# An attention and mixture-of-experts block on one core: last rotations ahead of the last second layer, gate products moved a batch earlier, routing in twelve pieces, half of one product's split on VectorE

## The chip, the cores and the metric

The kernel runs on one core of a Trainium2 chip. Its time is the device time of an execution in microseconds (us). The kernel before took 405.18 us, the median of three runs (404.32 to 405.48). Five engines work side by side: TensorE (PE), VectorE (DVE), ScalarE (ACT), GpSimd (POOL), and SyncE (SP), which issues DMAs. Each runs its own program in order; they meet only at semaphores.

## The reference, cut to what matters

The input is 4 batches of 512 tokens with 128 features. After a first normalisation, `xn`, the result is `x + attention(xn) + ffn(xn)`:

```
h = layernorm(xn)
lin_out = linear_attention(h@wq_lin, h@wk_lin, h@wv_lin)          # elu + 1 features
win_out = window_attention(h@wq_loc, h@wk_loc, h@wv_loc, rel_bias) # 16 heads of 8, window 65
gate = sigmoid(relu(concat(lin_out, win_out, h) @ wg1 + bg1) @ wg2 + bg2)
attention = (gate * lin_out + (1 - gate) * win_out) @ wo + bo + xn

xf = layernorm(xn);  abel = gelu(xf @ abel_w + abel_b)
logits = xf @ gate_w_moe;  two of 8 experts per token, softmax over the two logits
eo = gelu(xf @ w1[e] + b1[e]) @ w2[e] + b2[e];  moe = weighted sum of the two
nonabel = moe @ (expm(gens[0]) @ expm(gens[1]) @ expm(gens[2]))
g = sigmoid(concat(abel, nonabel) @ mix_w + mix_b)
ffn = xn + abel * (1 - g) + nonabel * g
```

## The kernel before

The program has four stages. After loads and normalisation (to about 60 us of the span) comes the attention, a loop over 32 slots: batch b = 0 to 3, and in each batch eight pairs of heads, p = 0 to 7; n = 8b + p numbers the slots. Then come 15 expert tiles of 512 rows, and at the end the expert rows are read back and mixed.

**A slot of the attention.** TensorE makes the scores of pair n in two halves g = 0, 1 (`scores_for_exp`), and beside them the scores for the maxima of the pair eight slots later (`scores_for_max`). ScalarE takes the exponential of each half twice, into `pe` (f32) and `p1` (f16). What `p1` lost, `p2 = pe - p1`, is made on GpSimd, one instruction of 128x512 for each half. TensorE then multiplies `p1` and `p2` of slot n-1 with the values (`values`); it waits for `p2` half by half. `pe`, `p1` and `p2` have two buffers. VectorE reduces the maxima (`take_max`), sums the products (`take_values`), and does its share of the linear attention (`linear`, one step for each slot but p = 1).

**Beside the slots.** VectorE's `routing` is a generator; each `next(route, None)` runs one piece of it, at the end of a slot, and a `yield` ends a piece. Batches 2 and 3 get their queries and keys during batches 0 and 1: projected on TensorE, rounded on ScalarE, split into three bf16 parts on GpSimd (`left_over_queries`, `low_queries`) and, in batch 0, VectorE (`mid_queries`); then SP copies them into place (`late_queries_out`, `late_keys_out`), and after them the negated maxima (`negmax_in`), for which the first scores of a batch wait. In slots 16 to 29 GpSimd also issues 32 indirect DMAs (`row_to_slot`), which scatter the tokens' rows to their experts' tiles: two at the end of each slot of batch 2, three at the end of slots 24 to 28, one in slot 29. In batch 3 TensorE and VectorE step through the matrix exponential (`expm_step`), and slots 1 to 3 hold the gate's first products (`gate_hidden`, three f32 products of 512 columns), one batch each, in PSUM bank 0, with `gate_relu` behind them on ScalarE.

**The expert tiles.** In step u TensorE does the first layer of tile u, half of the rotation of tile u-2, the second layer of tile u-1, and the other half of the rotation. `rotated(t, j)` takes the sums `yT` of tile t and needs that VectorE has copied the half before it out (`rows_turned`); GpSimd then scatters the half with two indirect DMAs (`expert_rows_out`). The last step with a second layer is u = 15 (`NTILE`). There the second layer of tile 14 stands ahead of both rotations of tile 13.

Of the kernel before, what the change touches and what calls it, by code (L numbers as in the profile page):

```python
# [5 lines left out]
def attention_and_moe_block(nc, x, vecs, rows, w_loc, w_more, rel_t, w_cat, b_cat,  # L6
# [7 lines left out]
    P = 128  # L14
    NB, S, D = x.shape
# [49 lines left out]
    with ctx:  # L65
# [107 lines left out]
        def sg(name, shape, dt):  # L173
# [43 lines left out]
            logit_ps logit_made onehot_made rank_ps rank_taken etab_made order_made slots_made blank_made blanks_out z_in row_out  # L217
# [11 lines left out]
        z_out = [sem(f"z_out{b}") for b in range(NB)]  # L229
# [23 lines left out]
        Z_FIRST = 7  # L253
        ROWS_AT = {n: (2 * (n - 16), 2 * (n - 16) + 1) for n in range(16, 24)}
# [7 lines left out]
        def _(sp):  # L262
# [79 lines left out]
            for b in range(NB):  # L342
                sp.wait_ge(s["z_ready"], TB * (b + 1))
                sp.dma_start(z_rows[b * S:(b + 1) * S, :].rearrange("(t p) d -> p t d", p=P), z_of(b)).then_inc(z_out[b], 16)
            negmax_in(1)
            for b in range(NB):
# [14 lines left out]
                if b == 1:  # L361
                    sp.wait_ge(s["low_made"], 3 * NB)
                    for i in range(NB):
                        sp.wait_ge(z_out[i], 16)
                    staged_rows(0, Z_FIRST)

# [49 lines left out]
        def _(pool):  # L416
# [173 lines left out]
            for n in range(NPAIR * NB):  # L590
# [9 lines left out]
                for g in range(2):  # L600
# [5 lines left out]
                    nc.gpsimd.tensor_tensor(p2[:, n % 2, c], pe[:, n % 2, c], p1[:, n % 2, c], ALU.subtract).then_inc(s["p2_done"], 1)  # L606
# [60 lines left out]
        def _(te):  # L667
# [100 lines left out]
            def values(b, slot):  # L768
# [7 lines left out]
                for i in range(NBLK):  # L776
                    if i % 4 == 0:
                        te.wait_ge(s["p2_done"], 2 * n + i // 4 + 1)
# [64 lines left out]
            def beside_last_batch(p):  # L843
                if 1 <= p <= 3:
                    if p == 1:
                        te.wait_ge(s["oT_done"], NB - 2)
                        te.wait_ge(s["lin_free"], LIN_STEPS * (NB - 1))
                    else:
                        te.wait_ge(s["gh_done"], p - 1)
                    if p == 3:  # L850
                        te.wait_ge(s["oT_done"], NB - 1)
                    gate_hidden(p - 1, 0)
# [75 lines left out]
            for b in range(NB):  # L928
                for p in range(NPAIR):
# [40 lines left out]
                    if i4 == 1 and 2 <= h + 1 < NHALF:  # L970
                        if b == 0:
                            te.wait_ge(s["v32_done"], 5)
                        elif b + 2 < NB:
                            te.wait_ge(s["qk32_done"], 2 * (b + 2) + (1 if j == 0 else 2))
                        negmax_rows(h + 1)
                    if b == 0 and p == 7:
# [107 lines left out]
            for u in range(NTILE + 2):  # L1084
# [25 lines left out]
        def _(act):  # L1110
# [171 lines left out]
            for n in range(NPAIR * NB):  # L1282
                for g in range(2):
# [14 lines left out]
                    if n >= 2:  # L1298
                        act.wait_ge(s["p2_done"], 2 * n - 3 + g)
# [98 lines left out]
        def _(dve):  # L1398
# [127 lines left out]
            def routing():  # L1526
# [7 lines left out]
                for k in range(2):  # L1534
# [3 lines left out]
                    link(V.tensor_tensor(L(4), L(3), L(0), ALU.mult))  # L1538
                    link(V.tensor_reduce(R(2), L(4), AX.X, ALU.min))
# [17 lines left out]
                V.tensor_copy(rank, ps[:, 7, 0:(NT + 1) * E]).then_inc(s["rank_taken"], 1)  # L1557
                yield
# [6 lines left out]
                link(V.tensor_tensor(below, starts.rearrange("p (t e) -> p t e", t=1).broadcast_to((P, E, E)), upto, ALU.mult))  # L1565
                link(V.tensor_reduce(ends, below, AX.X, ALU.add))
# [6 lines left out]
                link(V.tensor_tensor(L(3), rank[:, 0:NT * E].rearrange("p (t e) -> p t e", e=E), row(starts, NT), ALU.add))  # L1573
                link(V.tensor_reduce(tile_e, past, AX.X, ALU.add))
# [376 lines left out]
```

## Time and profile before

| | |
|---|---|
| median of three runs | 405.18 us (404.32 to 405.48) |
| the profiled execution's own time | 404.78 us |
| its span, first to last instruction | 403.0 us |
| mean granted clock of TensorE | 0.895 of full speed |
| busy: TensorE, VectorE, ScalarE, GpSimd | 299.3, 282.4, 248.5, 240.2 us |

Busy times are sums over stages that have different limits. So the profile is read stage by stage: batch 0 from about 60 to 106 us, batch 1 to 152, batch 2 to 191, batch 3 to 240, the expert tiles to 367, and the end. 1.78 us of the execution's time lie outside the span.

### The profile page before, as it was taken

What the parts mean: (1) busy time and instruction counts of PE and PEld (TensorE: products, weight loads), DVE (VectorE), ACT (ScalarE), POOL (GpSimd) and SP (SyncE); (2) the same over time, 40 slices, a digit from 0 to 9 for tenths busy, and PEclk for the clock granted to TensorE, in tenths of its full rate; (3) what the DMA queues carried; (4) which work ended last, traced back from release to release, by engine and by line L of the source; (5) the groups of instructions that cost most, each with busy time, mean ns of one, the idle gap of its engine ahead of it and who ended that gap; (6) DMA issues with size and microseconds to landing.
All of it is one profiled execution on the core that took longest, in us unless ns stands there. A gap on an engine that the chain in (4) does not pass through costs nothing.

```text
span 403.0 us, 6897 instructions
## 1 busy us (share of the span) xinstructions
PE 299.3 (74%) x2343; PEld 237.2 (59%) x2343; DVE 282.4 (70%) x589; ACT 248.5 (62%) x394; POOL 240.2 (60%) x266
## 2 busy tenths in 40 slices
PE   1274589968676768776699996999999999995000
PEld 0152357857465656665566874678888888884000
DVE  3896952798479964686443568989898988973057
ACT  3288435776487675864653674799788888880000
POOL 7017685478765997988989770005455455466840
PEclk9996957898898886999899998999999999999555
DMA  7959439683500056100004126114455464311353
GB/s 168 173 145 235 112 104 160 130 108 98 145 0 7 2 161 180 38 29 31 28 34 136 42 60 158 53 52 132 123 138 165 119 151 131 85 41 46 87 156 104
DMA packets 46098, 40.99 MB, mean 102 GB/s; under 512 B 6000, under 2 KB 39265, under 8 KB 46064
## 3 DMA queue, kind: packets, MB, share of 16 engines
q1 hardware_dynamic: 35198, 30.51, 30.5%
q10 hardware_dynamic: 7922, 3.97, 6.1%
q0 software_dynamic: 2944, 6.08, 4.5%
q8 instruction: 19, 0.31, 0.3%
q14 instruction: 15, 0.12, 0.1%
HBM read 18.12 MB, written 12.14 MB: 75 GB/s over the span
## 4 chain that ended last, share of the span: by engine, by line
PE 38%; POOL 7%; DVE 7%; issue 4%; ACT 4%; DMA 3%; SPq 2%; DVEq 0%; POOLq 0%; ACTq 0%
POOL p L606 4%; PE ps L1053 3%; PE ps L1054 3%; PE ps L1055 3%; PE ps L1080 3%; PE ps L1036 3%; PE ps L1038 3%; PE ps L1037 3%; PE ps L1002 2%; DMA hidl<-expert_rows 2%; PE ps L865 1%; POOL slot_rows L587 1%; DVE back L1885 1%; SPq L303 1%; PE ps L806 1%
## 5 line engine op out<-in xcount | busy, mean ns | idle before, releaser
L644 POOL DMA_INDIRECT expert_rows<-yo,xt x60 | 58.5, 975 | 77.5 <-DVE yo L1846 66.8
L606 POOL TENSOR_TENSOR p<-pe,p 128x512 f16<-128x512 f32 x64 | 73.6, 1168 | 12.6 <-ACT pe L1306 6.7
L1591 DVE TENSOR_REDUCE nm<-ps 128x4 f32<-128x512 f32 x64 | 42.7, 687 | 28.8 <-PE ps L738 28.5
L1306 ACT ACTIVATE pe<-ps,small 128x512 f32<-128x512 f32 x64 | 44.0, 688 | 26.4 <-PE ps L764 26.1
L1306 ACT ACTIVATE p<-ps,small 128x512 f16<-128x512 f32 x64 | 44.0, 688 | 0.0
L1865 DVE TENSOR_TENSOR hidl<-ps,hidh 128x1024 fp32r<-128x1024 f32 x30 | 36.5, 1219 | 8.3 <-ACT hidh L1378 8.3
L735 PE MATMUL ps<-bs,identh 128*128 128x512 bf16 x64 | 28.6, 447 | 18.4 <-DVE nm L1591 10.4
L759 PE MATMUL ps<-idr,bt_r 128*128 128x256 f32 x128 | 36.8, 371 | 5.0 <-DMA q_even<-mvz 2.8
L1375 ACT ACTIVATE ps<-ps,bias 128x512 f32<-128x512 f32 x60 | 37.3, 661 | 0.7 <-PE ps L1038 0.5
L587 POOL DMA_INDIRECT slot_rows<-zst,rt_room x32 | 32.0, 999 | 8.7 <-issue 6.9
L1661 DVE TENSOR_REDUCE ot<-ps 64x72 f32<-64x216 f32 x64 | 24.2, 378 | 17.1 <-PE ps L782 16.6
L781 PE MATMUL ps<-vaug,p 128*128 128x54 bf16 x256 | 20.9, 193 | 15.5 <-POOL p L606 15.5
L1378 ACT ACTIVATE hidh<-ps 128x1024 fp32r<-128x1024 f32 x30 | 30.8, 1026 | 1.0
L759 PEld LDWEIGHTS ps<-idr,bt_r 128*128 128x128 f32 x128 | 22.4, 214 | 10.7 <-issue 4.7
L781 PEld LDWEIGHTS ps<-vaug,p 128*128 128x128 f16 x256 | 17.5, 101 | 18.6 <-POOL p L606 9.4
L1036 PE MATMUL ps<-xh,wh 128*128 128x512 f32 x60 | 25.0, 416 | 1.4 <-DVE hidl L1865 1.4
L1053 PE MATMUL ps<-hidh,wh 128*128 128x512 f32 x60 | 24.6, 410 | 0.9 <-DVE yT L1839 0.9
L1038 PE MATMUL ps<-xh,wl 128*128 128x512 f32 x60 | 23.6, 393 | 0.0
L1054 PE MATMUL ps<-hidl,wh 128*128 128x512 f32 x60 | 23.4, 390 | 0.0
L1055 PE MATMUL ps<-hidh,wl 128*128 128x512 f32 x60 | 23.4, 390 | 0.0
L1037 PE MATMUL ps<-xl,wh 128*128 128x512 f32 x60 | 23.4, 390 | 0.0
L1394 ACT ACTIVATE gs<-back,vec 128x4 f32<-128x4 f32 x4 | 1.2, 300 | 34.0 <-DVE back L1885 34.0
(306 smaller groups left out, 832.3 us busy)
## 6 DMA issues: line engine op xcount, KB each, us to landing
wr<-in_w_cat SPq DMA_DIRECT2D x15, 512.0 KB, 3.7
slot_rows<-lin_t ACTq DMA_DIRECT2D x15, 258.0 KB, 6.4
xt<-slot_rows SPq DMA_DIRECT2D x15, 258.0 KB, 3.4
k<-ks SPq DMA_DIRECT2D x18, 128.0 KB, 2.4
q_even<-qz SPq DMA_DIRECT2D x6, 256.0 KB, 4.2
q_odd<-qz SPq DMA_DIRECT2D x6, 256.0 KB, 5.7
q_even<-qz SPq DMA_DIRECT2D x12, 128.0 KB, 2.4
q_odd<-qz SPq DMA_DIRECT2D x12, 128.0 KB, 3.1
```

The source lines that it names most:

```text
L587: nc.gpsimd.indirect_dma_start(slot_rows, bass.IndirectOffsetOnAxis(ap=slot_of[:, k, n:n + 1], axis=0), zst[:, n, :], None).then_inc(s["ro ...
L606: nc.gpsimd.tensor_tensor(p2[:, n % 2, c], pe[:, n % 2, c], p1[:, n % 2, c], ALU.subtract).then_inc(s["p2_done"], 1)
L644: nc.gpsimd.indirect_dma_start(expert_rows, bass.IndirectOffsetOnAxis(ap=xt_i[:, t % XRING, i, P:P + 1], axis=0), yo[:, t % YRING, i, :], ...
L759: mm(bank[:, half * 256:(half + 1) * 256], bt_r[:, h, :], idr[:, :, :].rearrange("p a c -> p (a c)"), start=(half == 0), stop=False)
L781: mm(o, p1[:, n % 2, c], vaug[:, b, i, p, :], start=True, stop=False)
L1036: mm(o, wh[:, u % 2, w], xh[:, u % 2, :], start=True, stop=False)
L1038: mm(o, wl[:, u % 2, w], xh[:, u % 2, :], start=False, stop=True).then_inc(s["h_ps"], 1)
L1053: mm(o, wh[:, u % 2, w], hidh[:, u % 2, ch, :], start=(ch == 0), stop=False)
L1306: A(buf[:, n % 2, g * 512:(g + 1) * 512].rearrange("p (i a c) -> p i a c", a=2, c=BQ), src, ACT.Exp, bias=small[:, 1:2]).then_inc(s[done], 1)
L1375: A(ps[:, ch, :], ps[:, ch, :], ACT.Gelu, bias=bias[:, u % BRING, ch:ch + 1]).then_inc(s["hid_done"], 1)
L1591: V.tensor_reduce(nm[:, h % 2, 4 * g:4 * g + 4, i4], ps[:, g, :].rearrange("p (i c) -> p i c", c=P), AX.X, ALU.max, negate=True).then_inc( ...
L1865: V.tensor_tensor(hidl[:, u % 2, c, :], ps[:, c, :], hidh[:, u % 2, c, :].bitcast(f32), ALU.subtract).then_inc(s["hidl_done"], 1)
```

## The change

Four edits, and a bookkeeping one (two DMAs of `z_rows` share a semaphore).

- In step u = 15 both rotations of tile 13 stand ahead of the second layer of tile 14, on TensorE and in VectorE's copies.
- `gate_hidden` of batches 0 and 1 moves from slots 1 and 2 of batch 3 to slots 3 and 7 of batch 2, and from bank 0 to bank 7, between the transposes of maxima that use bank 7. That of batch 2 stays in slot 3 of batch 3.
- `routing` has twelve pieces instead of seven. They run in slots 2 to 5 of batch 0 and all eight of batch 1, where seven ran in slots 2 to 4 and 0 to 3. The weights of the two experts (`R(5)` to `R(7)`) come after `rank`, and ScalarE's small exponential for them moves from slot 4 to 7.
- In the slots of batch 2 (`SHARED`) GpSimd makes the first half of `p2` and VectorE the second, at the end of its slot (`probability_rest`), counted by a semaphore of its own.

The diff, cut to its core:

```
+        SHARED = range(2 * NPAIR, 3 * NPAIR)
...
@@ GpSimd, the loop over slots @@
-                    nc.gpsimd.tensor_tensor(p2[:, n % 2, c], pe[:, n % 2, c], p1[:, n % 2, c], ALU.subtract).then_inc(s["p2_done"], 1)
+                    if n not in SHARED or g == 0:
+                        nc.gpsimd.tensor_tensor(p2[:, n % 2, c], pe[:, n % 2, c], p1[:, n % 2, c], ALU.subtract).then_inc(s["p2_done"], 1)
...
@@ TensorE, values(b, slot) @@
-                    if i % 4 == 0:
-                        te.wait_ge(s["p2_done"], 2 * n + i // 4 + 1)
+                    if i == 4 and n in SHARED:
+                        te.wait_ge(s["p2_vector"], n - SHARED[0] + 1)
+                    elif i % 4 == 0:
+                        te.wait_ge(s["p2_done"], p2_count(n, i // 4))
...
@@ TensorE, beside_last_batch(p) @@
-                if 1 <= p <= 3:
-                    if p == 1:
-                        te.wait_ge(s["oT_done"], NB - 2)
-                        te.wait_ge(s["lin_free"], LIN_STEPS * (NB - 1))
-                    else:
-                        te.wait_ge(s["gh_done"], p - 1)
-                    if p == 3:
-                        te.wait_ge(s["oT_done"], NB - 1)
-                    gate_hidden(p - 1, 0)
+                if p == 3:
+                    te.wait_ge(s["oT_done"], NB - 1)
+                    te.wait_ge(s["lin_free"], LIN_STEPS * (NB - 1))
+                    gate_hidden(2, 0)
...
@@ TensorE, the loop over slots @@
+                        if h + 1 >= NHALF - 2:
+                            te.wait_ge(s["gh_done"], h + 1 - (NHALF - 3))
                         negmax_rows(h + 1)
+                    if b == 2 and p in (3, 7):
+                        te.wait_ge(s["negmaxT_done"], 6 + p // 4)
+                        te.wait_ge(s["oT_done"], p // 4 + 1)
+                        gate_hidden(p // 4, 7)
...
@@ TensorE, the expert tiles @@
-                if u == NTILE:
-                    second_layer(u - 1)
                 if u >= 2:
                     rotated(u - 2, 0)
-                if 1 <= u < NTILE:
+                if u == NTILE:
+                    rotated(u - 2, 1)
+                if 1 <= u <= NTILE:
                     second_layer(u - 1)
-                if u >= 2:
+                if u >= 2 and u != NTILE:
                     rotated(u - 2, 1)
...
@@ ScalarE, the loop over slots @@
-                if b == NB - 1 and 1 <= p <= 3:
-                    gate_relu(p - 1, 0)
-                if n == 4:
+                if b == 2 and p in (3, 7):
+                    gate_relu(p // 4, 7)
+                if b == NB - 1 and p == 3:
+                    gate_relu(2, 0)
+                if n == 7:
                     act.wait_ge(s["b1s"], 1)
...
@@ VectorE, routing() @@
                     link(V.tensor_tensor(L(4), L(3), L(0), ALU.mult))
+                    yield
                     link(V.tensor_reduce(R(2), L(4), AX.X, ALU.min))
...
                 V.tensor_tensor(R(3), R(1), R(0), ALU.subtract).then_inc(s["b1s"], 1)
+                V.tensor_tensor(onehot, L(1), L(2), ALU.add).then_inc(s["onehot_made"], 1)
                 yield
-                V.tensor_tensor(onehot, L(1), L(2), ALU.add).then_inc(s["onehot_made"], 1)
+
+                dve.wait_ge(s["rank_ps"], 1)
+                dve.wait_ge(s["order_made"], 3)
+                V.tensor_copy(rank, ps[:, 7, 0:(NT + 1) * E]).then_inc(s["rank_taken"], 1)
+                yield
                 dve.wait_ge(s["b1s"], 2)
                 link(V.tensor_scalar(R(5), R(4), 1.0, None, ALU.add))
...
                 link(V.tensor_tensor(below, starts.rearrange("p (t e) -> p t e", t=1).broadcast_to((P, E, E)), upto, ALU.mult))
+                yield
                 link(V.tensor_reduce(ends, below, AX.X, ALU.add))
...
@@ VectorE, the loop over slots @@
+            def probability_rest(n):
+                c = slice(512, 1024)
+                dve.wait_ge(s["p1_done"], 2 * n + 2)
+                dve.wait_ge(s["p_done"], 2 * n + 2)
+                dve.wait_ge(s["pv_ps"], n - 1)
+                V.tensor_tensor(p2[:, n % 2, c], pe[:, n % 2, c], p1[:, n % 2, c], ALU.subtract).then_inc(s["p2_vector"], 1)
...
-                    if b == 0 and 2 <= p <= 4 or b == 1 and p <= 3:
+                    if b == 0 and 2 <= p <= 5 or b == 1:
                         next(route, None)
+                    if n in SHARED:
+                        probability_rest(n)
```

Three places in the order of the engines' programs show it. First VectorE, slots 3 and 4 of batch 0. Rows that write `rt_room` or `r` are routing; `nm` is `take_max`, `ot` is `take_values`; `CAST qz` and `CAST ks` are `mid_queries` and `mid_keys` of batch 2. Before, from the third instruction on the second of the two experts:

```order
L1538 TENSOR_TENSOR rt_room<-rt_room 128x128
L1539 TENSOR_REDUCE r<-rt_room 128x16
L1540 TENSOR_TENSOR rt_room<-rt_room,r 128x128
L1546 TENSOR_TENSOR r<-r 128x16
L1591 TENSOR_REDUCE nm<-ps 128x4 x2
L1661 TENSOR_REDUCE ot<-ps 64x8x9 x2
L1548 TENSOR_TENSOR rt_room<-rt_room 128x128
L1550 TENSOR_SCALAR r<-r 128x16
L1551 RECIPROCAL r<-r 128x16
L1552 TENSOR_TENSOR r<-r 128x16
L1478 CAST qz<-qk_0 64x8x64 x2
L1482 CAST ks<-qk_0 128x512
```

The same place in the changed program:

```order
L1607 TENSOR_REDUCE nm<-ps 128x4 x2
L1684 TENSOR_REDUCE ot<-ps 64x8x9 x2
L1555 TENSOR_SCALAR rt_room<-rt_room 128x128
L1556 TENSOR_TENSOR rt_room<-logit,rt_room 128x128
L1547 TENSOR_REDUCE r<-rt_room 128x16
L1548 TENSOR_TENSOR rt_room<-rt_room,r 128x128
L1549 TENSOR_TENSOR rt_room<-rt_room 128x128
L1489 CAST qz<-qk_0 64x8x64 x2
L1493 CAST ks<-qk_0 128x512
```

Seven routing instructions that stood ahead of the casts now stand behind them: the last reduce, its comparison, the difference, the sum of the two choices (`onehot`), and the three of the weights. Second, GpSimd in batch 2, around two slots (`p<-pe,p` is `p2`, `slot_rows` the scatter), before and then after:

```order
L606 TENSOR_TENSOR p<-pe,p 128x512 x2
L587 DMA slot_rows<-zst,rt_room 7680x129 x2
L606 TENSOR_TENSOR p<-pe,p 128x512 x2
L502 CAST nms<-nm 128x8x4
L503 TENSOR_TENSOR nmr<-nm,nms 128x32
```

```order
L609 TENSOR_TENSOR p<-pe,p 128x512
L589 DMA slot_rows<-zst,rt_room 7680x129 x2
L609 TENSOR_TENSOR p<-pe,p 128x512
L504 CAST nms<-nm 128x8x4
L505 TENSOR_TENSOR nmr<-nm,nms 128x32
```

One of the two `p2` instructions of a slot is gone from here; it stands on VectorE at the end of its slot, as in slots 2 and 3 of batch 2, where `qlT`, `lt`, `vl` and `kl` are the linear attention:

```order
L1642 SCALAR_TENSOR_TENSOR qlT<-lt 128x512
L1645 TENSOR_TENSOR lt<-ps,rowb 128x512
L1673 TENSOR_TENSOR p<-pe,p 128x512
L1607 TENSOR_REDUCE nm<-ps 128x4 x2
L1684 TENSOR_REDUCE ot<-ps 64x8x9 x2
L1650 TENSOR_TENSOR vl<-ps,rowb 128x4x128
L1652 SCALAR_TENSOR_TENSOR kl<-lt 128x512
L1673 TENSOR_TENSOR p<-pe,p 128x512
```

Between two of them stand two reduces of `nm`, two of `ot` and the linear step. Third, TensorE at the last two steps of the expert tiles: `rr,yT` is a rotation (two products for each half), the rest the second layer's last products and its first ones. Before, at the start of the last second layer and at its end:

```order
L1080 MATMUL ps<-rr,yT 128x129 x2
L1053 MATMUL ps<-hidh,wh 128x512
...
L1055 MATMUL ps<-hidh,wl 128x512
L1080 MATMUL ps<-rr,yT 128x129 x8
```

After:

```order
L1086 MATMUL ps<-rr,yT 128x129 x6
L1059 MATMUL ps<-hidh,wh 128x512
...
L1061 MATMUL ps<-hidh,wl 128x512
L1086 MATMUL ps<-rr,yT 128x129 x4
```

Four of the eight rotation products that stood behind the last second layer stand ahead of it.

## Rows read from the trace of the kernel before

**Rows 1.** Page, part 4: the chain that ended last, by engine.
```profile
PE 38%; POOL 7%; DVE 7%; issue 4%; ACT 4%; DMA 3%; SPq 2%; DVEq 0%; POOLq 0%; ACTq 0%
```
**Rows 2.** Windows: stretch, length, busy of five engines, granted clock, DMA share, GB/s.
```profile
152.28:196.35 44.07, 33.45 (x392) 26.53 (x393) 27.56 (x55) 27.67 (x49) 37.63 (x42) 0.93 0.22 63
196.35:239.90 43.55, 39.95 (x368) 31.48 (x367) 21.78 (x66) 25.05 (x43) 35.74 (x39) 0.97 0.17 54
239.90:366.97 127.07, 121.02 (x632) 99.43 (x631) 108.11 (x168) 101.47 (x145) 53.23 (x55) 0.99 0.41 113
```
**Rows 3.** Waits of TensorE, 152 to 200 us: total, times, longest.
```profile
PE ps L781 <- POOL p L606: 10.2, 14, 1.8
```
**Rows 4.** Waits of TensorE, 200 to 245 us.
```profile
PE ps L781 <- POOL p L606: 0.6, 1, 0.6
```
**Rows 5.** Timeline of GpSimd in batch 2: start, duration, instruction, idle before.
```profile
168.13 2.27 POOL L606 TENSOR_TENSOR p<-pe,p 128x512 f16<-128x512 f32 x2
170.57 0.98 POOL L587 DMA_INDIRECT slot_rows<-zst,rt_room  x1 [0.17 <-issue]
172.84 2.27 POOL L606 TENSOR_TENSOR p<-pe,p 128x512 f16<-128x512 f32 x2
```
**Rows 6.** Waits of TensorE, 60 to 152 us.
```profile
PE ps L735 <- DVE nm L1591: 6.5, 3, 2.6
PE ps L686 <- issue: 2.8, 1, 2.8
PE ps L759 <- DMA q_odd<-mvz: 2.2, 1, 2.2
```
**Rows 7.** Timeline of VectorE in batch 0.
```profile
87.50 0.29 DVE L1539 TENSOR_REDUCE r<-rt_room 128x16 f32<-128x128 f32 x1
...
88.24 1.28 DVE L1591 TENSOR_REDUCE nm<-ps 128x4 f32<-128x512 f32 x2
...
90.23 0.29 DVE L1548 TENSOR_TENSOR rt_room<-rt_room 128x128 bf16<-128x128 f32 x1
...
91.14 0.88 DVE L1478 CAST qz<-qk 64x512 bf16<-64x512 f32 x2
```
**Rows 8.** Timelines of VectorE, ScalarE and GpSimd in batch 1.
```profile
116.45 1.05 DVE L1562 TENSOR_TENSOR win_t<-win_t 128x32 f32<-128x32 f32 x1
121.85 0.74 DVE L1614 COPY mvz<-ps 12x512 bf16<-12x512 bf16 x2
120.25 1.22 ACT L1196 ACTIVATE vaug<-win_t 128x1024 bf16<-128x1024 f32 x1
125.83 2.38 POOL L460 TENSOR_TENSOR qk<-qk,qz 64x512 f32<-64x512 f32 x2 [4.04 <-ACT qz L1162]
```
**Rows 9.** Timelines of GpSimd, SP and TensorE at the end of batch 1.
```profile
137.79 2.38 POOL L460 TENSOR_TENSOR qz<-qk,qz 64x512 bf16<-64x512 f32 x2
140.20 4.58 SPq L303 DMA_DIRECT2D q_odd<-qz  x6
152.28 0.79 PE L759 MATMUL ps<-idr,bt_r 128*128 128x256 f32 x2 [2.80 <-DMA q_even<-mvz]
```
**Rows 10.** Timeline of VectorE: the same instruction in batches 2 and 3.
```profile
172.46 3.21 DVE L1637 SCALAR_TENSOR_TENSOR kl<-lt 128x512 f32<-128x512 f32 x1
223.57 0.68 DVE L1637 SCALAR_TENSOR_TENSOR kl<-lt 128x512 f32<-128x512 f32 x1
```
**Rows 11.** The chain that ended last, in batch 3: start, duration, what.
```profile
211.23 0.86 PE ps L826 x2
```
**Rows 12.** Timelines of TensorE and GpSimd at the end of the expert tiles.
```profile
364.11 0.50 PE L1053 MATMUL ps<-hidh,wh 128*128 128x512 f32 x1 [0.93 <-DVE yT L1839]
369.69 0.68 PE L1080 MATMUL ps<-rr,yT 128*128 128x129 f32 x4 [0.61 <-DVE yo L1846]
368.53 0.95 POOL L644 DMA_INDIRECT expert_rows<-yo,xt  x1 [1.65 <-DVE yo L1846]
377.36 0.96 POOL L644 DMA_INDIRECT expert_rows<-yo,xt  x1 [0.31 <-issue]
```

More of the change, by code:

```diff
@@ L216, in attention_and_moe_block @@
             lin_ps lin_free lin_min lin_exp lin_q_made lin_k_made vl_ones
-            logit_ps logit_made onehot_made rank_ps rank_taken etab_made order_made slots_made blank_made blanks_out z_in row_out
+            logit_ps logit_made onehot_made rank_ps rank_taken etab_made order_made slots_made p2_vector blank_made blanks_out z_in row_out
             s_ps max_taken negmax_split negmaxT_ps negmaxT_done
@@ L228, in attention_and_moe_block @@
         k_in = [sem(f"k_in{b}") for b in range(NB)]
-        z_out = [sem(f"z_out{b}") for b in range(NB)]
+        z_out = [sem(f"z_out{b}") for b in range(NB - 1)]
         xt_in = [sem(f"xt_in{i}") for i in range(XRING)]
@@ L253, in attention_and_moe_block @@
         Z_FIRST = 7
+        SHARED = range(2 * NPAIR, 3 * NPAIR)
+        p2_count = lambda n, g: 2 * n + g + 1 if n < SHARED[0] else SHARED[0] + n + 1 if n in SHARED else 2 * n + g + 1 - NPAIR
         ROWS_AT = {n: (2 * (n - 16), 2 * (n - 16) + 1) for n in range(16, 24)}
@@ L343, in _ @@
                 sp.wait_ge(s["z_ready"], TB * (b + 1))
-                sp.dma_start(z_rows[b * S:(b + 1) * S, :].rearrange("(t p) d -> p t d", p=P), z_of(b)).then_inc(z_out[b], 16)
+                sp.dma_start(z_rows[b * S:(b + 1) * S, :].rearrange("(t p) d -> p t d", p=P), z_of(b)).then_inc(z_out[min(b, 2)], 16)
             negmax_in(1)
@@ L362, in _ @@
                     sp.wait_ge(s["low_made"], 3 * NB)
-                    for i in range(NB):
-                        sp.wait_ge(z_out[i], 16)
+                    for i in range(NB - 1):
+                        sp.wait_ge(z_out[i], 32 if i == 2 else 16)
                     staged_rows(0, Z_FIRST)
@@ L1298, in _ @@
                     if n >= 2:
-                        act.wait_ge(s["p2_done"], 2 * n - 3 + g)
+                        if n - 2 in SHARED and g == 1:
+                            act.wait_ge(s["p2_vector"], n - 2 - SHARED[0] + 1)
+                        else:
+                            act.wait_ge(s["p2_done"], p2_count(n - 2, g))
                         if g == 0:
@@ L1552, in routing @@
                 link(V.tensor_tensor(R(7), R(4), R(6), ALU.mult))
-                yield
-                dve.wait_ge(s["rank_ps"], 1)
-                dve.wait_ge(s["order_made"], 3)
-                V.tensor_copy(rank, ps[:, 7, 0:(NT + 1) * E]).then_inc(s["rank_taken"], 1)
                 yield
@@ L1573, in routing @@
                 link(V.tensor_tensor(L(3), rank[:, 0:NT * E].rearrange("p (t e) -> p t e", e=E), row(starts, NT), ALU.add))
+                yield
                 link(V.tensor_reduce(tile_e, past, AX.X, ALU.add))
@@ L1580, in routing @@
                     link(V.tensor_reduce(R(2 + k), L(4 + k), AX.X, ALU.add))
+                    if k == 0:
+                        yield
                 for k in range(NPICK):
@@ L1632, in linear @@
                     if b == 0:
-                        dve.wait_ge(z_out[2], 16)
-                        dve.wait_ge(z_out[3], 16)
+                        dve.wait_ge(z_out[2], 32)
                     V.tensor_tensor(vl[:, :, 0:P], bank, bias(1), ALU.add).then_inc(s["lin_free"], 1)
@@ L1854, in _ @@
                     add_projection(3, 6)
-                if u == NTILE:
-                    y_biased(u - 1)
                 if u >= 2:
                     rows_turned(u - 2, 0)
+                if u == NTILE:
+                    rows_turned(u - 2, 1)
                 if u < NTILE:
@@ L1866, in _ @@
                                         ALU.subtract).then_inc(s["hidl_done"], 1)
-                if 1 <= u < NTILE:
+                if 1 <= u <= NTILE:
                     y_biased(u - 1)
@@ L1870, in _ @@
                     second_low(u + 1)
-                if u >= 2:
+                if u >= 2 and u != NTILE:
                     rows_turned(u - 2, 1)
```

## The prediction

> **What bounds the kernel now.** First the page's chain of work that ended last: TensorE holds 38% of it, and GpSimd and VectorE 7% each [rows 1]. So no engine bounds the whole; the stages have to be taken apart. The windows do that [rows 2]. In the expert tiles TensorE is busy 121.02 of 127.07 us, and nothing in the change makes that work less. In batch 2 (the first window, which ends as slot 25 begins) GpSimd is busiest, 37.63 of 44.07, and TensorE has 33.45; in batch 3 it is the other way round, 39.95 against 35.74 of 43.55.
>
> Then the waits. In batch 2 TensorE waits 10.2 us for `p2`, in 14 places [rows 3], and 0.6 more as batch 3 begins [rows 4]. GpSimd's timeline says why: one `p2` pair starts 4.71 us after the last (172.84 - 168.13), and between them lie 2.27 for the pair and two scatters [rows 5]. So the slots of batch 2 go at GpSimd's pace. Before batch 2 TensorE waits in three kinds of place [rows 6]: 6.5 us for VectorE's reduces, which stand behind pieces of routing; 2.8 with no releaser named, at the keys of batch 3 (a semaphore, taken up below); and 2.2 for the negated maxima at the start of batch 1. At the start of batch 2 the same DMA costs 2.80 [rows 9].
>
> **The change part by part.** The sum is made against the profiled execution, 404.78 us; the median of three runs is 0.40 above it.
>
> *Half of `p2` on VectorE.* GpSimd loses half of 2.27, 1.13 us, from each of eight slots; its period falls to about 3.6. TensorE's stretch without its waits is 44.07 - 10.2 = 33.9 for nine slots, 3.8 for one, so GpSimd is no longer the slowest and the 10.2 + 0.6 = 10.8 us of waiting may go. VectorE takes 8 halves. The trace has no such instruction there; the nearest row is `kl`, also 128x512 with both inputs in SBUF: 0.68 us in batch 3, but 3.21 in batch 2, where it began 0.4 us ahead of the `p2` pair of 172.84 and ended 0.6 behind it [rows 5, 10]. So beside GpSimd it can stand still until GpSimd is through. VectorE has the room: 27.56 + 8 x 0.68 = 33.0 us in a stretch that would be about 40. What its half delays is its own `take_max` and `take_values` of the next slot; TensorE needs the half itself only after four groups of scores of the next slot. Walking through the slots with these durations I find 0.5 us of waiting in slot 3, 0.3 in slot 6, and one collision of 1.13: 2.0 given back. Bounds: nothing given back, 10.8; each half delayed by a whole GpSimd instruction, 8 x 1.13 = 9.0 given back, 1.8. I take **-8.8**.
>
> The Trainium skill (SBUF — State Buffer, Who interferes with whom) says that a VectorE instruction with two SBUF inputs and a GpSimd instruction that reads SBUF exclude each other for the whole of the one that began first. The two rows of `kl` agree with it. By that rule alone, if every half came second, the term would be the lower bound, and the total that of the first rival.
>
> *The gate's products.* Each is three products of 0.86 us [rows 11], 2.58. Two of them leave batch 3 and enter batch 2, so TensorE's sum doesn't change. In batch 2 they lengthen slots 3 and 7, where GpSimd and VectorE use the time to catch up. In batch 3 slots 1 and 2 come down to 43.55 - 5.16 - 0.6 over seven slots, 5.4 us a slot, while GpSimd with three scatters needs 4.71 + 0.98 + 0.30 = 5.99 in slots 24 to 28. Over four slots it falls 2.4 us behind, but it enters batch 3 without the lag that it has now (the 0.6 us [rows 4]), and `p2` has two buffers, a slot's slack. I take **+0.5**; bounds 0 (all hidden) and +5.2 (batch 3 gives nothing back). `gate_relu` on ScalarE moves with them, two short instructions; ScalarE is busy 27.67 of 44.07 in batch 2. Bank 7 is free there between the transposes of slots 1, 5 and 1, so the new waits stand behind work that is done.
>
> *Routing.* The arithmetic stays; what counts is what stands behind it. In batch 0 seven instructions no longer precede VectorE's casts of the queries of batch 2: 88.24 - 87.50 = 0.74 and 91.14 - 90.23 = 0.91, together 1.65 us [rows 7]. Behind the casts come GpSimd's low parts, SP's twelve copies and the negated maxima, for which TensorE waits 2.2 at batch 1. The chain is 1.65 shorter, and the wait is long enough to show it. Bounds: 0, if TensorE itself arrives no earlier; 2.8, if also one collision of 1.13 goes. I take **-1.65**.
>
> In batch 1 the piece from 116.45 to 121.85, 5.4 us, stands ahead of the copy `mvz` of the maxima [rows 8]; TensorE's keys of batch 3 use the same bank and wait 2.8 for that copy. Now three instructions stand there, some 0.7 us by their times in batch 0 (0.91 less one of 0.29) [rows 7]. Next late is ScalarE, busy with `vaug` until 121.47; with its key projection and two casts, 2 us, GpSimd's low-order chain begins at about 123.4 instead of 125.83, **-2.4**. From there GpSimd runs without idle to the low queries at 137.79, SP's copies begin at 140.20, and TensorE starts batch 2 12.1 us later [rows 9]; all that moves as one. Bounds 0 and 2.8. In the later slots of batch 1 routing pieces now stand where none did, but they end before batch 2's scatters, which need their table.
>
> *The end.* GpSimd issues the last eight scatters with a start every (377.36 - 368.53) / 7 = 1.26 us, and idles 1.65 us ahead of them until VectorE has copied the first half of tile 13 [rows 12]. That rotation needs only `yT` of tile 13, which released the second layer at 364.11; ahead of the second layer its first half is copied out by about 365.4, when GpSimd still scatters tile 12. The idle shrinks to the usual 0.31: **-1.35**. The second layer of tile 14 starts about 2 us later, but both rotations of tile 13 are then done: a rotation and copy take 1.29 (0.68 + 0.61), two take 2.58. Tile 14's first rotation stays near 369.7 and its copy comes by 371; GpSimd wants it four scatters after 367.2, at 372.2. Bounds: 0.4, if tile 14 is a microsecond later than so, and 1.35. What follows (read back, mixing, output) begins as much earlier and is the same.
>
> The semaphore shared by two DMAs costs nothing: its reader waits for both, as before.
>
> Sum: -8.8 + 0.5 - 1.65 - 2.4 - 1.35 = -13.7; 404.78 - 13.7 = **391.1 us**.
>
> **The rivals.**
>
> *VectorE's half meets GpSimd each time.* Its term is 1.8 instead of 8.8: 398.1. For it: 3.21 in [rows 10]. Against: GpSimd makes its half as soon as ScalarE delivers, VectorE at the end of the slot, when GpSimd scatters.
>
> *Routing gains nothing*, because VectorE has as many instructions in batch 1 as before, and the reduces for which TensorE waited 6.5 us only come late in other slots: 395.1.
>
> *Batch 3 goes at GpSimd's pace* and doesn't give back the moved products: +5.2 instead of +0.5, 395.8. For it: 5.99 against 5.4 us a slot.
>
> *Slower: VectorE becomes the bound of batch 2.* If its half had to wait for all that GpSimd has queued in a slot, 3.6 us, each would take 4.3, and VectorE 27.56 + 8 x 4.3 = 62.0 us, 17.9 more than the stretch; batch 3 gives back 5.16, routing 4.05, the end 1.35: 404.78 + 17.9 - 10.6 = 412.1. It decides at (44.07 + 10.6 - 27.56) / 8 = 3.4 us for one half. For it: `kl` waited for two queued instructions. Against: only one `p2` instruction is now queued at a time. The same section of the Trainium skill infers that such an instruction doesn't exclude the writing of indirect DMAs' descriptors; by that the scatters would hold nothing up. No run here shows it yet.
>
> *The change doesn't do what it says:* the waits for `p2` only change their name, and losses meet gains within a microsecond.
>
> **How the numbers follow.** The sum as above 0.55; half of `p2` collides 0.17; routing gains nothing 0.11; batch 3 at GpSimd's pace 0.10; no change 0.03; slower 0.04. The range: all terms at their good bounds give 404.78 - 10.8 - 5.6 - 1.35 = 387.0, and a clock above 0.93 in batch 2 [rows 2], if TensorE stands less, up to 2 more: 385. At the other end the collision rival, 398.1, and some of another: 399. What a measurement can tell from no change is 0.3%, 1.2 us. Faster 0.55 + 0.17 + 0.11 + 0.10 = 0.93, same 0.03, slower 0.04.
>
> **What would show it.** Right: TensorE's waits for `p2` in batch 2 fall from 10.2 to 2 us or less; VectorE's new instruction has a mean near 0.8; batch 1 starts some 2 and batch 2 some 4 us earlier, slot 4 of batch 3 about 13; the wait without a name at the keys is gone; GpSimd's idle of 1.65 at the end is 0.3. Wrong: the new instruction above 1.8 on average, TensorE waiting for VectorE in batch 2 as long as it did for GpSimd, a new wait in batch 3 for `p2`, or boundaries of batches 1 and 2 where they were. The largest error would be in the 8.8: four engines come within a few tenths of one another there, and I have only followed them.

## The result and the profile after

The changed kernel takes **394.63 us** (median of 4 runs, 394.12 to 394.98) against 404.75 (4 runs, 403.62 to 405.48): a ratio of 0.974, 95% interval 0.9705 to 0.978. The profiled execution is one of 394.12 us with a span of 392.4, 10.6 below that of before. The prediction was 391.1; the time lies inside its range. By the medians the change gave 10.1 us, by the profiled executions 10.7, for the 13.7 of the forecast.

The chain that ended last, by engine, answers to [rows 1]:

```profile
PE 48%; DVE 26%; issue 8%; SPq 5%; DMA 5%; POOL 4%; ACT 3%; DVEq 0%; POOLq 0%; ACTq 0%
```

VectorE holds 26% now, after 7%. The windows say in which stage. Of after: batch 2 (slots 16 to 24), slots 25 to 27, slot 28 to the last scatter (columns as in [rows 2]):

```profile
148.06:186.92 38.86, 36.73 (x404) 28.44 (x405) 32.89 (x64) 27.62 (x50) 30.13 (x35) 0.92 0.24 71
186.92:214.20 27.28, 21.29 (x167) 17.21 (x166) 15.05 (x36) 12.23 (x23) 23.46 (x27) 0.81 0.23 73
214.20:368.30 154.10, 140.38 (x837) 115.71 (x835) 121.64 (x203) 114.03 (x167) 71.89 (x73) 0.98 0.35 98
```

The last two of these stages in the kernel before:

```profile
196.35:222.20 25.85, 23.50 (x180) 17.00 (x179) 10.75 (x35) 12.52 (x22) 22.16 (x27) 0.94 0.23 72
222.20:377.36 155.16, 140.13 (x837) 115.89 (x835) 121.51 (x203) 114.00 (x167) 73.51 (x75) 0.98 0.36 99
```

Added up: batch 2 starts 4.22 us earlier (148.06 after 152.28 in [rows 9]), batch 2 is 5.21 shorter (44.07 in [rows 2]) although it now holds two gate products of 2.58, slots 25 to 27 are **1.43 longer** although they lost these 5.16, the stretch to the last scatter is 1.06 shorter, and what follows it 1.54 shorter (the last scatter starts 392.4 - 368.3 = 24.1 us ahead of the span's end, before 403.0 - 377.36 = 25.64). -4.22 - 5.21 + 1.43 - 1.06 - 1.54 = -10.6. The last item need not be the change's: from the last scatter to GpSimd's first product on the rows read back it is 10.2 us in this one execution of before and 8.3 to 9.3 in those of all other kernels here, those with the old end of the expert tiles too.

So one stage is out of line, the one that should have given the products' time back. Waits of TensorE in after, first in batch 2, then in slots 25 to 27:

```profile
PE ps L786 <- DVE p L1673: 1.5, 2, 1.1
PE ps L786 <- POOL p L609: 0.5, 1, 0.5
...
PE ps L865 <- DVE pw L1752: 3.0, 4, 2.1
PE ps L865 <- DVE bt L1748: 2.9, 1, 2.9
```

The same wait in slots 25 to 27 of the kernel before, which had none for `bt`:

```profile
PE ps L865 <- DVE pw L1729: 1.5, 4, 0.6
```

The 10.2 us for `p2` [rows 3] are 2.0, as forecast. Slots 25 to 27 have 5.9 us in which TensorE (L865, a product of the matrix exponential) waits for VectorE's step before it (`bt`, `pw`), after 1.5. Timelines of VectorE and GpSimd there (start, duration, instruction, idle before; the `pw` of L1772 is the seed with which VectorE starts the exponential):

```profile
183.53 2.58 DVE L1673 TENSOR_TENSOR p<-pe,p 128x512 f16<-128x512 f32 x1
186.03 0.68 DVE L1772 SCALAR_TENSOR_TENSOR pw<-wm,ident 128x128 f32<-128x128 f32 x3
...
188.14 2.94 DVE L1695 TENSOR_TENSOR on<-ot,orec 128x512 f32<-128x512 f32 x1
191.11 0.56 DVE L1748 TENSOR_SCALAR bt<-ps 128x384 f32<-128x384 f32 x1
...
202.62 2.25 DVE L1642 SCALAR_TENSOR_TENSOR qlT<-lt 128x512 f32<-128x512 f32 x1
```
```profile
183.16 1.16 POOL L609 TENSOR_TENSOR p<-pe,p 128x512 f16<-128x512 f32 x1
184.28 1.27 POOL L490 TENSOR_TENSOR xs<-xs,rowb 128x512 f32<-128x512 f32 x1
185.72 1.25 POOL L589 DMA_INDIRECT slot_rows<-zst,rt_room  x1 [0.17 <-issue]
187.27 0.96 POOL L589 DMA_INDIRECT slot_rows<-zst,rt_room  x1 [0.30 <-issue]
188.24 2.28 POOL L609 TENSOR_TENSOR p<-pe,p 128x512 f16<-128x512 f32 x2
...
202.04 2.27 POOL L609 TENSOR_TENSOR p<-pe,p 128x512 f16<-128x512 f32 x2
```

VectorE's half of `p2` in slot 23 (0.70 in the median of the eight, 2.58 here) ends 0.56 after GpSimd's `p2` and residual bias `xs` are through; `on` (0.69 elsewhere), the division of batch 2's window output, ends 0.56 after the `p2` pair of slot 24; `qlT` does the same in slot 26. Each time VectorE stands until GpSimd has finished. `bt` stands behind `on`, and TensorE behind `bt`. TensorE then runs slower, too (six products, 0.94 us at full clock):

```profile
191.72 1.42 PE L865 MATMUL ps<-pw,bt 128*128 128x128 f32 x6 [2.94 <-DVE bt L1748]
197.29 0.94 PE L865 MATMUL ps<-pw,bt 128*128 128x128 f32 x6 [0.30 <-DVE pw L1752]
206.32 1.65 PE L865 MATMUL ps<-pw,bt 128*128 128x128 f32 x6 [2.14 <-DVE pw L1752]
```

The granted clock of this stretch is 0.81 (0.94 before). Without the moved 5.16 us the stretch would be 20.69 of which TensorE is busy 18.34; it is busy 21.29, 2.95 more, and waits 3.6 more: together the 6.6 that are missing.

### The profile page after: what moved, and what is told of

Its sections match the earlier page's. It is cut to its first block, busy times and chain, and to the rows that moved or that the text cites. A ratio compares the mean times of both kernels' runs of the same rounds, so it can differ in the third digit from the quotient of the medians.

```text
span 392.4 us, 6911 instructions
## 1 busy us (share of the span) xinstructions
PE 297.6 (76%) x2343; PEld 236.2 (60%) x2343; DVE 293.6 (75%) x597; ACT 248.1 (63%) x394; POOL 232.5 (59%) x258
## 4 chain that ended last, share of the span: by engine, by line
PE 48%; DVE 26%; issue 8%; SPq 5%; DMA 5%; POOL 4%; ACT 3%; DVEq 0%; POOLq 0%; ACTq 0%
DVE nm L1607 4%; POOL expert_rows L647 3%; PE ps L738 3%; PE ps L1060 3%; PE ps L1061 3%; PE ps L1059 3%; PE ps L1042 3%; PE ps L1044 3%; PE ps L1043 3%; SPq L290 2%; PE ps L741 2%; PE ps L1086 2%; DVE ot L1684 2%; PE ps L762 2%; PE ps L865 2%
## 5 line engine op out<-in xcount | busy, mean ns | idle before, releaser
L609 POOL TENSOR_TENSOR p<-pe,p 128x512 f16<-128x512 f32 x56 | 64.7, 1170 | 17.6 <-ACT pe L1315 8.7
L1607 DVE TENSOR_REDUCE nm<-ps 128x4 f32<-128x512 f32 x64 | 42.4, 686 | 25.8 <-PE ps L741 25.1
L1684 DVE TENSOR_REDUCE ot<-ps 64x72 f32<-64x216 f32 x64 | 24.1, 376 | 4.4 <-PE ps L787 3.8
L786 PE MATMUL ps<-vaug,p 128*128 128x54 bf16 x256 | 19.9, 192 | 7.3 <-POOL p L609 5.7
L1086 PEld LDWEIGHTS ps<-rr,yT 128*128 128x128 f32 x120 | 17.7, 189 | 6.4 <-DVE yT L1864 2.8
```

Source lines behind the costliest of these rows:

```text
L786: mm(o, p1[:, n % 2, c], vaug[:, b, i, p, :], start=True, stop=False)
L1607: V.tensor_reduce(nm[:, h % 2, 4 * g:4 * g + 4, i4], ps[:, g, :].rearrange("p (i c) -> p i c", c=P), AX.X, ALU.max, negate=True).then_inc( ...
```

## The experiments

Two theories on the missing 6.6 us came first. **A**: the gate products had covered the exponential's round trips between TensorE and VectorE, and those lie bare now. **B**: VectorE and GpSimd set the pace of batches 2 and 3 together. The runs in one table: median, ratio to the kernel before measured beside it (medians 404.44 to 405.34) with its interval, and from each profile the start of batch 2, the length of slots 16 to 24, of slots 25 to 27, and from slot 28 to the last scatter (us; the edges of most windows are rounded to 0.1).

| kernel | median | ratio | batch 2 at | 16-24 | 25-27 | to last scatter |
|---|---|---|---|---|---|---|
| before (profile) | 404.75 | 1 | 152.3 | 44.1 | 25.9 | 155.2 |
| changed | 394.63 | 0.974 (0.9705-0.978) | 148.1 | 38.9 | 27.3 | 154.1 |
| half_only | 399.06 | 0.988 (0.984-0.993) | 152.8 | 37.7 | 26.3 | 155.3 |
| gates_only | 401.58 | 0.9945 (0.992-0.997) | 153.1 | 43.8 | 22.5 | 155.9 |
| routing_only | 399.14 | 0.984 (0.978-0.989) | 147.1 | 44.6 | 25.4 | 156.3 |
| tail_only | 403.94 | 0.9987 (0.996-1.001) | 154.4 | 42.8 | 26.0 | 154.8 |
| gates_back | 392.21 | 0.970 (0.967-0.974) | 147.1 | 37.6 | 26.3 | 154.7 |
| norm_late | 389.71 | 0.961 (0.956-0.966) | 148.1 | 39.1 | 21.5 | 155.5 |
| xs_late | 387.95 | 0.957 (0.953-0.962) | 147.6 | 38.6 | 20.4 | 155.9 |
| both_late | 388.45 | 0.9575 (0.953-0.962) | 147.7 | 38.6 | 20.5 | 156.1 |
| gates_back_both | 388.87 | 0.960 (0.956-0.964) | 147.0 | 36.1 | 25.1 | 154.1 |
| seven_halves | 394.44 | 0.974 (0.971-0.977) | 147.6 | 40.4 | 25.3 | 154.5 |
| weights_early | 388.20 | 0.958 (0.956-0.9605) | 147.4 | 38.5 | 20.3 | 156.0 |
| bias_late_all | 389.83 | 0.962 (0.9585-0.965) | 147.1 | 39.1 | 20.3 | 157.0 |

**half_only**: the hunks of the diff on `p2` alone (and the bookkeeping edit), on the kernel before.

> Only the halves of p2 on VectorE in batch 2, everything else as in the kernel before (gate products in batch 3). Theory A, the gate products cover the round trips of the matrix exponential in batch 3 and cost nothing there: batch 2 loses the 10 us of waiting for p2, batch 3 stays at its 41.2 us, 395 us in all. Theory B, the halves are worth only what the whole change gained between the start of batch 2 and slot 28 of batch 3 (3.8 us), because VectorE and GpSimd set the pace of both batches together: 401 us.

Batch 2 became 6.4 us shorter and slots 25 to 27 not shorter: 399, between the theories. TensorE still waits 4.9 us for `p2` (3.3 for VectorE's halves, 1.6 for GpSimd's).

**gates_only**: the hunks on the gate products alone.

> Only the gate products of batches 0 and 1 moved into batch 2, p2 whole on GpSimd, routing and end as before. By the prediction's own term batch 3 becomes 4.7 us shorter and batch 2, where TensorE waits 10.2 us for GpSimd anyway, hardly longer: 400 us. Theory A: batch 3 stays at 41 us or gets longer, since the exponential's round trips lie bare: 404 to 406 us.

```profile
196.90:219.40 22.50, 17.71 (x168) 13.87 (x167) 11.09 (x36) 12.03 (x22) 19.27 (x24) 1.00 0.27 79
```

The window of slots 25 to 27: 3.4 us shorter at a clock of 1.00, with 0.5 us of waiting for `bt`. That leaves 1.8 of the moved 5.16, about as much as TensorE waits longer for `p2` there (0.6 us in the kernel before):

```profile
PE ps L781 <- POOL p L606: 2.4, 4, 0.8
```

So with `p2` whole on GpSimd the rival of batch 3 at GpSimd's pace does show, at about a third of its price. Batch 2 stayed (43.8 after 44.1), since the products lie in what had been waits. 401.6, so **theory A falls**: taken out of batch 3 by themselves, the products do give most of their time back.

**routing_only** and **gates_back** (the changed kernel with batch 3 as it was before):

```diff
-                 if p == 3:
-                     te.wait_ge(s["oT_done"], NB - 1)
-                     te.wait_ge(s["lin_free"], LIN_STEPS * (NB - 1))
-                     gate_hidden(2, 0)
+                 if 1 <= p <= 3:
...
+                     gate_hidden(p - 1, 0)
```

> Only the routing in twelve pieces. If the shorter chains ahead of the negated maxima are worth what the starts of batches 1 and 2 show (2.6 and 1.6 us earlier), 400.5 us; if batch 2 takes it back because GpSimd sets its pace, 404 us.

> The changed kernel with the three gate products of each batch in batch 3 again. Theory A: batch 2 falls from 38.9 to 34 us or little more and batch 3 goes from 42.6 back to about 41.2, 389 us. Theory B, batch 2 cannot go below 38 us without the gates because GpSimd and VectorE set its pace: no gain, 394 to 396 us. The prediction's term (batch 3 gives the products' time back): also 394 us or a little less, but with batch 2 at 34 and batch 3 at 47 us.

Routing alone gave 5.4 us by the medians, and batch 2 at GpSimd's pace took nothing back. gates_back is 2.4 us faster than the changed kernel (its slowest run, 393.20, is below the fastest there, 394.12, though the intervals of the two ratios overlap), and by the profiles it takes 64.0 us from batch 2 to slot 28 for 66.2: halves and moved products, each a gain alone, are a loss together. Batch 2 without products stopped at 37.6, not 34: theory A's size was wrong here too.

That leaves the collision of the timelines above. **Theory C**: what the products turned into is VectorE standing behind GpSimd at the ends of slots 23 and 24, with the clock that TensorE loses behind `bt`. **Theory D**: GpSimd, without idle of more than 0.30 us from slot 22 to slot 28, holds batch 3 whatever VectorE does. Four runs tell them apart. **norm_late** moves the division behind the exponential's first step:

```diff
                             expm_step()
+                            if p == 1:
+                                normalise(b - 1)
                             expm_step()
...
-                    if p == 0 and b >= 1:
+                    if p == 0 and 1 <= b < NB - 1:
                         normalise(b - 1)
```

**xs_late** moves GpSimd's bias instead; **both_late** does both, and **gates_back_both** both in gates_back:

```diff
-                if p == 7:
+                if p == 7 and b != 2:
                     residual_bias(b)
+                if n == 30:
+                    residual_bias(2)
```

> The changed kernel, with VectorE's division of batch 2's window output by its sums (two instructions, of which the second took 2.94 us beside GpSimd's p2) put behind the exponential's first step instead of ahead of it. Theory C, this collision and the clock lost while TensorE stands for bt are what the moved gate products turned into: TensorE's 2.94 us for bt falls below 0.5, the stretch from slot 25 to slot 28 from 27.3 to 24.5 us, of which GpSimd, without idle until slot 28, lets about 2.2 through: 392.4 us. Theory D, GpSimd's three scatters and two p2 a slot hold batch 3 in any case: 394.6 us, with the wait moved to p2.

> The changed kernel, with GpSimd's residual bias of batch 2 (1.27 us at the end of slot 23) moved to slot 30. Theory C: VectorE's half of slot 23, 2.58 us behind GpSimd's p2 and this bias, falls to about 1.3, all behind it comes 1.3 earlier, 393.3 us. Theory D: GpSimd's unbroken chain into batch 3 is 1.4 us shorter, 393.2 us, but with the wait for bt as long as before. If neither counts, 394.6 us.

> Both moves in the changed kernel. Theory C: 391 us, with batch 3 at a granted clock above 0.9 up to slot 28 where it had 0.81. Theory D: 393.2 us as for the residual bias alone.

> Both moves in the version with the gate products in batch 3 (392.2 us). There TensorE still waited 1.4 us for bt and 1.3 us for VectorE's half of slot 23. If both waits go: 389.5 us. If the gate products covered them and GpSimd sets the pace: 391.5 to 392.2 us.

norm_late: VectorE around `bt`, TensorE behind it, and the window of slots 25 to 27:

```profile
188.66 0.56 DVE L1748 TENSOR_SCALAR bt<-ps 128x384 f32<-128x384 f32 x1 [0.81 <-PE ps L860]
189.28 0.94 PE L865 MATMUL ps<-pw,bt 128*128 128x128 f32 x6 [0.17 <-DVE bt L1748]
...
189.72 1.70 DVE L1695 TENSOR_TENSOR on<-ot,orec 128x512 f32<-128x512 f32 x1
```
```profile
187.20:208.70 21.50, 17.75 (x168) 13.95 (x167) 12.06 (x36) 12.30 (x23) 18.45 (x23) 1.00 0.28 83
```

xs_late, the same places:

```profile
182.82 1.36 DVE L1675 TENSOR_TENSOR p<-pe,p 128x512 f16<-128x512 f32 x1
...
186.42 2.72 POOL L609 TENSOR_TENSOR p<-pe,p 128x512 f16<-128x512 f32 x2
...
187.24 0.88 DVE L1697 TENSOR_TENSOR on<-ot,orec 128x512 f32<-128x512 f32 x1
188.15 0.56 DVE L1750 TENSOR_SCALAR bt<-ps 128x384 f32<-128x384 f32 x1
...
188.77 0.94 PE L867 MATMUL ps<-pw,bt 128*128 128x128 f32 x6 [0.72 <-DVE bt L1750]
```
```profile
186.20:206.60 20.40, 17.35 (x169) 13.80 (x167) 11.21 (x36) 12.17 (x23) 17.57 (x22) 1.00 0.27 84
```

In norm_late the division still stands beside GpSimd (1.70), but TensorE hardly waits behind it: 0.3 us for the division itself, 0.17 for `bt` in place of 2.94, clock 1.00 in place of 0.81, 5.8 us off the stretch. In xs_late the half is down to 1.36 and the division to 0.88: it comes in between the two `p2` of slot 24, the second of which began only as the first had ended and now takes 1.56 for 1.16. The stretch is 20.4, near the 20.69 worked out above. **Theory C holds, D falls**: GpSimd still idles at most 0.30 us at a time there, and it lets slots 25 to 27 go through in 20.4 us. The gain was larger than expected (4.9 and 6.7 us for 2.2 and 1.3), because I had let GpSimd hold it and had not counted the clock. Both moves together give no more than one.

Not all of it stays. Of the 6.9 us that xs_late gains on the changed kernel in slots 25 to 27, 1.9 go again behind slot 28 (155.9 for 154.1): 0.7 in slots 28 to 31, and 1.1 between them and the first expert tile, in a stretch whose clock is 0.71 for 0.81. TensorE waits for `p2` in neither.

gates_back_both, 388.87, is 3.3 us below gates_back; TensorE waits there 0.2 us for `bt` after 1.4. It is as fast as both_late (runs of 388.50 to 389.51 and 387.23 to 388.85): without the collision these runs can't tell whether the moved products are worth anything.

**seven_halves** takes VectorE's half of slot 23 away and leaves the bias: `SHARED = range(2 * NPAIR, 3 * NPAIR - 1)`, with `len(SHARED)` for `NPAIR` in `p2_count`.

> The changed kernel with the second half of p2 in slot 23 on GpSimd again (seven halves on VectorE instead of eight). Theory C: VectorE's 2.58 us at the end of slot 23 are gone, the exponential's seed comes earlier, TensorE's wait for bt shrinks by up to 1.9 us if the later collision with GpSimd's p2 of slot 24 doesn't grow: 391 to 393 us. Theory D: GpSimd has one half more in its unbroken chain, 395.5 us.

VectorE, then GpSimd:

```profile
184.65 3.70 DVE L1772 SCALAR_TENSOR_TENSOR pw<-wm,ident 128x128 f32<-128x128 f32 x3
...
189.78 3.34 DVE L1695 TENSOR_TENSOR on<-ot,orec 128x512 f32<-128x512 f32 x1
```
```profile
184.29 2.27 POOL L609 TENSOR_TENSOR p<-pe,p 128x512 f16<-128x512 f32 x2
186.52 1.27 POOL L490 TENSOR_TENSOR xs<-xs,rowb 128x512 f32<-128x512 f32 x1
...
190.29 2.27 POOL L609 TENSOR_TENSOR p<-pe,p 128x512 f16<-128x512 f32 x2
```

No gain, 394.4: the exponential's seed came into the half's place and stood 3.70 us behind `p2` and bias; TensorE waited 3.9 for `bt`. The form of theory C that blames the half is wrong. What counts is GpSimd's row of arithmetic without a gap: the half, the seed, the division and `qlT`, each with two SBUF inputs, all stood to the end of such a row. (The division of xs_late, above, got in where GpSimd's next instruction began only as the last one ended.)

**weights_early** (built on xs_late) and **bias_late_all** (all of GpSimd's residual biases late, on the changed kernel) look for more, the first in batch 1. There the piece of three small routing instructions had taken 3.2 us (after):

```profile
114.59 1.03 DVE L1567 TENSOR_SCALAR r<-r 128x16 f32<-128x16 f32 x1
115.66 0.25 DVE L1568 RECIPROCAL r<-r 128x16 f32<-128x16 f32 x1
115.95 1.79 DVE L1569 TENSOR_TENSOR r<-r 128x16 f32<-128x16 f32 x1
117.78 0.74 DVE L1630 COPY mvz<-ps 12x512 bf16<-12x512 bf16 x2
```

```diff
                V.tensor_copy(rank, ps[:, 7, 0:(NT + 1) * E]).then_inc(s["rank_taken"], 1)
-               yield
                dve.wait_ge(s["b1s"], 2)
...
                link(V.tensor_tensor(R(7), R(4), R(6), ALU.mult))
+               yield
                yield
```

> The version with the late residual bias (387.95 us), with the three small instructions that make the routing weights (128x16 each, 3.2 us together beside GpSimd) moved from the end of slot 9, ahead of the copy of the maxima, to the end of slot 8, where VectorE idles 2.2 us. If they hold up the copy and through it batch 2: TensorE's 0.58 us for the copy go and batch 2 starts up to a microsecond earlier, 387 us. If ScalarE's values are what comes last there: 388 us as before.

> The changed kernel with all of GpSimd's residual biases (1.27 us each, at the ends of slots 7, 15 and 23) moved to slots 29 to 31. The one of slot 23 alone gave 387.95 us. If the other two also hold VectorE's or GpSimd's work up where something waits for it: 386 to 387 us. If what ends the waits at the starts of batches 1 and 2 is the negated maxima's chain, with which these two have nothing to do: 388 us.

weights_early: batch 2 starts at 147.4 after 147.6, 388.2: the piece was long but held nothing up. bias_late_all was no faster than xs_late, 389.8. The stretch behind slot 28 is 1.1 us longer, of which little comes from waits in the attention: TensorE does wait 2.7 us (2.3 in xs_late) for the last division (1.11 us beside two of the biases in a row, 0.69 in xs_late) and 1.1 for `p2`, for which it doesn't wait there in xs_late, but the last second layer starts only 0.15 us later behind slot 28 than in xs_late (146.28 and 146.13). The rest comes in that layer, 5.86 us at a clock of 0.71 for 4.29 at 1.00 in xs_late:

```profile
352.37:358.23 5.86, 5.02 (x16) 3.76 (x16) 1.18 (x2) 0.00 (x0) 4.55 (x5) 0.71 0.18 56
```

The same loss shows next, in tail_only.

**tail_only**: the hunks on the expert tiles alone, 12 runs.

> Only the two rotations of tile 13 ahead of the second layer of tile 14, everything else as in the kernel before. The prediction's term: GpSimd's idle of 1.65 us ahead of the last eight scatters becomes 0.3, 1.35 us less in all, a ratio of 0.9967. Rival: the second layer that now starts later, or the reading back behind the scatters, takes it: ratio 1.000, with the idle elsewhere.

GpSimd's scatters of the last tiles and the window of the last second layer, in tail_only, then the same window and the scatter that had the idle in after:

```profile
372.07 0.96 POOL L644 DMA_INDIRECT expert_rows<-yo,xt  x1 [0.30 <-issue]
374.25 0.95 POOL L644 DMA_INDIRECT expert_rows<-yo,xt  x1 [1.22 <-DVE yo L1846]
```
```profile
366.92:372.80 5.88, 5.03 (x17) 3.75 (x17) 1.18 (x2) 0.00 (x0) 4.56 (x5) 0.71 0.18 56
```
```profile
358.11:362.36 4.25, 3.41 (x17) 2.59 (x17) 1.18 (x2) 0.00 (x0) 3.24 (x4) 1.00 0.18 58
```
```profile
359.46 0.96 POOL L647 DMA_INDIRECT expert_rows<-yo,xt  x1 [0.30 <-DVE yo L1871]
```

The idle of 1.65 [rows 12] is 0.30 in both. But in tail_only's profile the last second layer ran at a clock of 0.71, tile 14 came 1.6 us later, and an idle of 1.22 stands ahead of its scatters where 0.30 was: 1.35 - 0.92 = 0.43 left. In the profiles of the changed kernel and of six others with this edit the clock stayed at 1.00; those of gates_back (5.88 us) and bias_late_all (5.86) show the same loss. TensorE's two waits ahead of this layer are 1.35 and 0.61 us in tail_only and bias_late_all as in the changed kernel. By time the edit alone can't be told from nothing (0.996 to 1.001).

## Why the prediction was right, and where it was off

- **The mechanism of the main term was right, its size better than forecast.** The waits for `p2` fell from 10.2 to 2.0, and batch 2 with its products is 10.4 us shorter (44.07 + 5.16 - 38.86) for the forecast 8.8. But the term is not one of the halves alone: half_only gives 6.4 in batch 2, since 4.9 us of waiting stay; the products moved in fill them. The clock of batch 2, which the range let rise above 0.93, was 0.92.
- **The step that failed is "the gate's products", +0.5 with bounds 0 and +5.2.** It measured +6.6, outside its bounds, because I let only GpSimd's `p2` hold batch 3 and priced VectorE's collisions (one of 1.13 in batch 2) for TensorE's wait on the half itself. What stood behind the half, the seed, the division and `bt`, I didn't follow into batch 3, though the rows of `kl` [rows 10] had shown the effect, and GpSimd's bias behind the `p2` of slot 23 (1.27 us) is nowhere in the sum. norm_late and xs_late give 5.8 and 6.9 back in slots 25 to 27 without touching halves or products.
- **Luck.** The time lies in the range by errors that offset one another and by the room that the range left for the collision rival: the products came out 6.1 above their term, batch 2 1.6 better than its own, routing 0.2, the end 1.25 better, where 1.5, as said above, need not be the change's.
- **The rivals.** Two of them had priced the total well (395.1, 395.8), neither by what happened: routing gained its 4.2; batch 3 did not give the products back, as the other had it, but TensorE doesn't wait for `p2` in slots 25 to 27 at all. The collision rival (each half late) is wrong, the eight halves have a median of 0.70; its mechanism is the one at work, on other instructions. Its counter-argument, that VectorE makes its half when GpSimd scatters, doesn't hold as it stands: the `kl` of 172.46 [rows 10] began in a scatter, too (171.86 to 172.81), and stood for the `p2` behind it. The prediction read the rows of `kl` as an agreement on who waits; they show that the two engines exclude each other, but `kl` began first, and it was `kl` that waited. The slower rival's price, 3.4 for one half, was reached by none.
- **Routing** was sized well: batch 2 starts 4.22 earlier for 4.05, in routing_only 5.1. For batch 1 the starts are 103.25 and 105.89, 2.64 earlier for 1.65. My 0.7 us for the three instructions were 3.2, without effect, as weights_early shows: GpSimd's low-order chain begins behind ScalarE's casts in both (at 121.75 in the changed kernel, at 121.38 there), as I had it.
- **The end**: -1.35 by its mechanism, of which 1.06 shows in the stretch, and it hangs on the clock. What is not explained is why the clock fell in the last second layer in three of the ten profiles with this edit and not in the others.

By the words of "What would show it": waits for `p2` 2.0 (right); the new instruction's mean is (six of about 0.7, one of 1.39, one of 2.58) 1.0 for 0.8; the wait without a name at the keys is 0.58 after 2.80, not quite gone, and the one at the queries (L682, now L685) 1.81 after 1.02; the start of slot 28 is 8.0 earlier for 13, the one sign that pointed at the failure.

## What to carry to other kernels

Work moved to VectorE with two SBUF inputs can cost its duration plus what GpSimd has in hand (2.58 us for 0.70 here), and the delay is paid by whoever waits for the instruction behind it: follow VectorE's queue past the new instruction to the next one that TensorE waits for. Where GpSimd does arithmetic back to back at such a place, moving one of its instructions that nobody waits for (here 1.27 us, for 6.7 us) can be worth more than the change itself; the version xs_late, 387.95 us, is faster than both kernels. Terms measured one at a time needn't add: by the medians they gave 5.5 (halves), 3.0 (products), 5.4 (routing) and 1.0 (end, within the noise), 14.9 in all, and together 10.1. Without the products (gates_back) the other three do add, 12.4 for 11.9; what is missing is what the products meet there.

## What the runs showed of the hardware

A short instruction can stand for long: 128x16 elements took 1.79 us on VectorE beside a GpSimd instruction of 2.16, and a seed of three 128x128 instructions 3.70 instead of 0.68. The Trainium skill (SBUF — State Buffer, Who interferes with whom) says that a VectorE instruction with two SBUF inputs and a GpSimd instruction that reads SBUF exclude each other, the one that issues first holding the pair to its end. That they exclude each other, these rows show. Which of them stands can't be told from the recorded starts: `on` (188.14) began 0.10 us ahead of GpSimd's `p2` and `kl` [rows 10] 0.38, and both ended 0.56 behind it; whether GpSimd's had been issued earlier, the rows don't show. Each began while GpSimd was in a scatter with a `p2` right behind it. In batches 2 and 3 of all 14 kernels there are twelve such places with a VectorE instruction of 128x512, `p2` starting 0.10 to 0.51 us after it, and in all twelve VectorE stood, 2.06 to 3.34 us for 0.7. The row of 1.03 for a `TENSOR_SCALAR` with one input fits the section's sentence that this operation can take the pair as well, when its operands meet conditions that it refers to. So the engines don't meet at semaphores alone, as was said ahead of the prediction.

GpSimd's scatters stand for such instructions, too. Over the traces of all 14 kernels, leaving out the first of the 32 `slot_rows` scatters in each, 57 take over 1.1 us. All 57 begin while VectorE is in an instruction with two SBUF inputs, as the row of 185.72 does, and end 0.83 to 0.86 us behind it; the 353 that begin at any other time take 0.95 to 1.02. (The first scatter takes 1.21 us even with no such instruction beside it, as in the kernel before.) The same section of the Trainium skill infers that such an instruction leaves descriptor writing alone. The measurement says otherwise of these indirect DMAs, by some 0.27 us each in the changed kernel, which is little and not what made the time; whether it is the writing that waits or the reading of the offsets isn't separated here.

TensorE's clock went with its waits: 0.81 in the stretch with two waits of over 2 us, 1.00 in the same stretch with none above 0.72 (xs_late), and there 3.9 us less were spent on the same products.
